# One dst tile of x in five attention batches: fetched row by row from SP, with indices in registers

**Profile.** The page is one execution under the profiler, slowest core; times in us unless marked ns, Lnnn a source line. Parts: engine busy times, 40 slices in busy tenths (PEclk is TensorE's granted clock), DMA queues, the critical chain, the costliest instruction groups (busy, mean ns, idle before and its releaser), DMA issues. The chain is left out here.

```text
span 2262.7 us, 29369 instructions
## 1 busy us (share of the span) xinstructions
PE 1367.9 (60%) x7723; PEld 1051.0 (46%) x7723; DVE 1377.2 (61%) x6021; ACT 890.3 (39%) x2454; POOL 1764.2 (78%) x1425
## 2 busy tenths in 40 slices
PE   2466666666676662533333333229999999995670
PEld 1344444444444442533333333226777777774550
DVE  4366455555565553866656565547798888885440
ACT  3557553222222221322222222217766666663450
POOL 7777777777777776888888888877778888888783
PEclk9788767888878886555555555559999999997885
DMA  8945444444444454865666666546756666655499
GB/s 313 357 100 110 89 84 106 109 97 105 96 109 109 98 146 87 243 186 154 168 173 162 178 159 181 115 85 183 194 130 125 128 118 115 138 112 97 65 190 188
DMA packets 307940, 322.63 MB, mean 143 GB/s; under 512 B 210786, under 2 KB 215144, under 8 KB 307778
## 3 DMA queue, kind: packets, MB, share of 16 engines
q1 hardware_dynamic: 177986, 229.54, 30.3%
q0 software_dynamic: 115088, 65.25, 25.3%
q10 hardware_dynamic: 14704, 26.00, 3.5%
HBM read 175.74 MB, written 144.91 MB: 142 GB/s over the span
## 5 line engine op out<-in xcount | busy, mean ns | idle before, releaser
L1047 PE MATMUL bank<-parts,same 128*128 128x64 f32 x980 | 220.5, 422 | 413.3 <-DVE same L669 413.3
L488 POOL DMA_INDIRECT places<-in_x,places x352 | 342.1, 972 | 108.7 <-issue 100.9
L1047 PEld LDWEIGHTS bank<-parts,same 128*128 128x128 f32 x980 | 212.8, 331 | 421.1 <-ACT parts L992 421.1
L499 POOL DMA_INDIRECT agg_sums<-sums,dst_row x196 | 315.1, 1608 | 65.1 <-issue 58.8
L499 POOL DMA_INDIRECT att_sums<-sums,sum_row x196 | 310.3, 1583 | 69.2 <-issue 58.2
L1146 PE MATMUL bank<-catT,w 128*128 128x512 f32 x490 | 259.4, 612 | 1.6 <-ACT catT L1011 1.4
L1159 PEld LDWEIGHTS bank<-w2r,gT 128*128 128x128 f32 x1568 | 208.3, 195 | 91.0 <-issue 82.8
L488 POOL DMA_INDIRECT big<-agg_sums,src_key x196 | 191.7, 978 | 62.1 <-issue 57.6
L488 POOL DMA_INDIRECT places<-att_sums,src_key x196 | 191.1, 975 | 62.0 <-issue 53.3
L685 DVE BATCH_NORM_STATS2 stats<-places 128x6 f32<-128x64 f32 x548 | 78.2, 212 | 247.2 <-DMA places<-in_x,places 247.1
L1089 PE MATMUL bank<-big 128*128 128x391 bf16 x392 | 155.6, 397 | 120.0 <-DVE big L757 117.3
(11 more groups left out here) (143 smaller groups left out, 3081.0 us busy)
## 6 DMA issues: line engine op xcount, KB each, us to landing
att_sums<-places SPq DMA_DIRECT2D x49, 552.5 KB
area<-att_sums SPq DMA_DIRECT2D x49, 544.0 KB, 4.7
agg_sums<-places SPq DMA_DIRECT2D x49, 520.0 KB, 2.9
key_row<-key_dram ACTq DMA_DIRECT2D x98, 256.0 KB, 4.7
x_dram<-area SPq DMA_DIRECT2D x49, 512.0 KB, 2.8
area<-x_dram SPq DMA_DIRECT2D x98, 256.0 KB, 4.7
area<-agg_sums SPq DMA_DIRECT2D x98, 256.0 KB, 4.1
area<-in_x SPq DMA_DIRECT2D x48, 512.0 KB, 3.5
```

What stands on the lines that cost most here:

```text
L488: pool.indirect_dma_start(out=to, out_offset=None, in_=table, in_offset=bass.IndirectOffsetOnAxis(ap=row, axis=0)).then_inc(s, 16)
L499: pool.indirect_dma_start(out=table, out_offset=bass.IndirectOffsetOnAxis(ap=row_of(j), axis=0), in_=values[:, j, :], in_offset=None, comp ...
L1047: ins = T.matmul(to[:, i * width:(i + 1) * width], same[b % 2][:, pieces(j) + i * P:pieces(j) + (i + 1) * P], values[:, j, :], start=(j == ...
```

**Starting point.**

- median of three runs: 2268.79 us
- the profiled execution, its own time: 2264.72 us
- its span: 2262.7 us
- GpSimd busy: 1764.2 us (78%)
- VectorE busy: 1377.2 us (61%)
- TensorE busy: 1367.9 us (60%)
- ScalarE busy: 890.3 us (39%)
- granted TensorE clock, mean: 0.76
- DMA packets: 307,940

**Reference program.**

```python
h = relu(layernorm(x))
# attention: rows = src, cols = dst, 4 heads of 16
q, k, v = h[src] @ Wq, h[dst] @ Wk, h[dst] @ Wv
e_att = exp(clip(sum_per_head(q * k), -10, 10))
out = segment_sum(e_att / (segment_sum(e_att, src)[src] + 1e-8) * v, src)
x = x + out
h = relu(layernorm(x))
# network: mean of h over the edges of a node, twice
h1 = relu(mean_over_dst(h[src]) @ W1l + b1 + h @ W1r)
x = x + mean_over_dst(h1[src]) @ W2l + b2 + h1 @ W2r
```

**Modification.** In batches 15, 23, 31, 39 and 47 the last dst tile of x no longer comes by a gather. SP loads each of its 128 indices from SBUF into a register and issues a DMA of one row of 256 bytes, 16 rows in each of the rounds 0 to 39, into one of two tiles in a free place. VectorE and ScalarE wait for that tile as well, and read it in place of the eighth tile of the batch.

```diff
+BY_SP = range(15, 15+8*5, 8)
+SP_ROWS = P // 8
+assert BY_SP[0] > LATE and BY_SP[-1] < ROUNDS and SP_ROWS * BY_SP.step == P
...
+        at += R8 * D
+        x_tile = [free[:, at + n * D:at + (n + 1) * D] for n in range(2)]
...
-            return x_pair[i % NB], got_x[i % NB], (i // NB + 1 - elsewhere) * 128
+            without = len([e for e in BY_SP if e <= i and e % NB == i % NB])
+            return x_pair[i % NB], got_x[i % NB], (i // NB + 1 - elsewhere) * 128 - without * 16
+
+        def tiles_of(i):
+            tiles = [pair_of(i)[0][:, n // 2, n % 2, :] for n in range(2 * TILES)]
+            if i in BY_SP:
+                tiles[-1] = x_tile[BY_SP.index(i) % 2]
+            return tiles
+
+        def tile_landed(i):
+            return got_tile[BY_SP.index(i) % 2], 16 * P * (BY_SP.index(i) // 2 + 1)
...
+            def rows_of_x(c):
+                t, part = divmod(c, BY_SP.step)
+                if t >= len(BY_SP):
+                    return
+                if c == 0:
+                    sp.wait_ge(x_rows_ready, 2)
+                for p in range(part * SP_ROWS, (part + 1) * SP_ROWS):
+                    row = sp.value_load(x_rows[p:p + 1, BY_SP[t], 2 * TILES - 1:2 * TILES], min_val=0, max_val=N - 1)
+                    sp.dma_start(x_tile[t % 2][p:p + 1, :], x[bass.ds(row, 1), :]).then_inc(got_tile[t % 2], 16)
...
                 if 0 <= c - FIND_FROM + 1 < FINDS:
                     load_lo_row(c - FIND_FROM + 1)
+                rows_of_x(c)
...
-                gather_x(i)
+                gather_x(i, range(2 * TILES - (i in BY_SP)))
...
-                    ins = V.bn_stats(stats[:, r, :], of[:, r, :])
+                    ins = V.bn_stats(stats[:, r, :], of[r])
...
                 dve.wait_ge(landed_of, landed)
-                pair = pair.rearrange("p j e d -> p (j e) d")
-                statistics(pair, 2 * TILES, True)
+                if i in BY_SP:
+                    dve.wait_ge(*tile_landed(i))
+                statistics(tiles_of(i), 2 * TILES, True)
...
                 act.wait_ge(landed_of, landed)
+                if i in BY_SP:
+                    act.wait_ge(*tile_landed(i))
...
-                        ins = A.activation(h_pair[:, j, e, :], pair[:, j, e, :], ACT.Relu,
+                        ins = A.activation(h_pair[:, j, e, :], tiles_of(i)[2 * j + e], ACT.Relu,
```

More of the change, by code:

```diff
@@ L187, in gnn_kernel @@
         b2all = free[:, at:at + R8 * D]
-        assert at + R8 * D <= ROUNDS * TILES * D
+        at += R8 * D
+        x_tile = [free[:, at + n * D:at + (n + 1) * D] for n in range(2)]
+        assert at + 2 * D <= ROUNDS * TILES * D
         key_row = two(sb, "key_row", [P, TILES * P])
@@ L268, in gnn_kernel @@
         waits_met = sem("waits_met")
+        got_tile = two(sem, "got_x_tile")
         got_early = [sem(f"got_x_early{n}") for n in range(len(EARLY))]
@@ L813, in _ @@
                 dve.wait_ge(rstd_ready, b)
-                deviations(x1_e[:], TILES)
+                deviations([x1_e[:, r, :] for r in range(TILES)], TILES)
                 link(V.scalar_tensor_tensor(out=ssq[:, 0:TILES], in0=ssq2[:, 0:TILES], scalar=D * EPS, in1=diff[:, 0:TILES], op0=ALU.add, op1=ALU.add))
@@ L825, in node_statistics @@
                 dve.wait_ge(rstd_ready, OUT + s)
-                statistics(xa[s % NX], R8, True)
+                statistics([xa[s % NX][:, r, :] for r in range(R8)], R8, True)
             def node_norm(s):
```

**Forecast.** The prediction took GpSimd's chain of indirect DMAs to set the pace where the change acts: 2268.8 us less 6.4 us for five gathers gives 2262.4 us. It predicted 2262.5 us, range 2256 to 2288 us.

**Outcome.** New time over old: 1.108, so slower.

The changed kernel takes 2508.75 us, the median of four runs (2506.01 to 2511.67), against 2266.44 us before (the three runs told above and one of 2260.69 us): a ratio of 1.108, with a 95% interval of 1.1062 to 1.1098. It is 242 us slower.

What follows compares the result with a forecast made beforehand.

Steps and rivals of the forecast that it cites:

- The pace is set by GpSimd, and five gathers are worth 6.4 us at the end.: Attention part, 250 to 850 us: GpSimd issues indirect DMAs back to back; five gathers fewer at 1.28 us save 6.4 us.
- A row costs 0.55 to 0.7 us of SP's time, about 10 us a round, which fits.: SP's steady rounds: register load plus one-row DMA estimated at 0.55 to 0.7 us, against 15.9 us of waiting a round.
- SP enters its rounds late, at 87 us, and must be at round 20 near 350 us, which allows 0.7 us a row.: SP's start to round 20, where VectorE needs low bytes: 13 us a round, 2 already used, leaves 0.7 us a row.
- If a row costs 0.9 us, the kernel ends near 2297 us.: Strongest contrary case: SP reaches round 20 at 413 us, some 60 us late; chance of over 0.3% slower 0.28.
- the 25 us that were reckoned: At round 20, in the 0.9 us case: batches in flight absorb perhaps 25 of SP's some 60 us lateness.
- The fetched tiles land in time.: End of the attention part: SP's last row is fetched about nine batches before it ends; no waiting time was added.

**Why the prediction was wrong.**

The cause of the 242 us is that SP, which had room, ran out of it: a row fetched through a register took 1.28 us of its time, sixteen rows and the round's other DMAs took 22.2 us, and the round that the kernel runs at was 17.8 us. (A round is SP's work beside one batch.) The row of low key bytes, which VectorE needs from round 20 on, stands in the same program behind those rows: it went out at 528.39 us, where the kernel before had it at 356.91 us, and all engines came to wait for it. With constant row numbers, which leave the register loads out and fetch wrong rows of x, the kernel with the same 640 row DMAs took 2256.56 us, 0.9963 of the kernel before.

- **The pace is set by GpSimd, and five gathers are worth 6.4 us at the end.** Right as a mechanism. With the row numbers put in as constants the attention part ended 7.1 us earlier, and the kernel gained 0.37% (0.23% to 0.51%).
- **A row costs 0.55 to 0.7 us of SP's time, about 10 us a round, which fits.** This is the step that failed. It was 1.28 us and 20 us. The register load and its arithmetic stood in no row, and the estimate took them for about a quarter to half a microsecond. By the medians of the trace the load took 0.50 us, the register operations and the check 0.24 us, the DMA's issue 0.26 us, and 0.28 us lay between them. The sum of the two halves would not have told it either: the loads alone took 0.62 us and the DMAs alone, with constant addresses, 0.33 us a row, and neither alone slowed the kernel (2256.82 us in one run with the loads alone). What they lack is 0.07 us of register work for the computed address and 0.22 us by which a load between DMA issues is slower than a load among loads.
- **SP enters its rounds late, at 87 us, and must be at round 20 near 350 us, which allows 0.7 us a row.** Right, and the useful part. The low-byte row went out at 356.91 us before. With eight rows in a round and two tiles in place of five (10.2 us for eight at the change's price) it went at 358.44 us and the time was 1.0001 of before; with sixteen it went at 528.39 us.
- **If a row costs 0.9 us, the kernel ends near 2297 us.** The right way to the loss, a late round 20 less what the batches in flight absorb. It counts one stall and no more, which would do at 0.9 us a row, where a round is 16.3 us and so under 17.8 us. (The range given ended at 2288 us, short even of this 2297 us.) At 1.28 us there were two parts. The first is the stall at round 20: the low-byte row was 171.5 us late, VectorE stood still for 169.4 us and GpSimd for 148.8 us, so the batches in flight absorbed about 20 us, near the 25 us that were reckoned. The second is the pace: from 528 us to 982 us SP made twenty rounds of 22.7 us, 4.9 us longer than 17.8 us each, 98 us in all. GpSimd's 20 other waits for the sums come to 257.5 - 148.8 = 109 us. Over the attention part, the idle time ahead of GpSimd's scatters grew from 69.2 to 318.6 us, 249.4 us; its gathers took 8.9 us less (7.3 us of work, 1.6 us of idle time) and its scatters 0.9 us more. That makes 241.4 us, and the part ended 241.5 us later.
- **The fetched tiles land in time.** The prediction's sum has no term for them. Not so: the first was awaited for 11.7 us, and the other deadlines were hidden by the earlier stop. With the low-byte row issued by ScalarE the kernel took 2405.77 us in one run, VectorE waited 133.1 us for the five tiles, and batch 47, the last of the five, began 137.1 us later than before: 640 rows at SP's price don't fit beside the attention part.

Putting eight loads ahead of their eight DMAs cut SP's round from 22.2 to 18.6 us before round 20 and from 22.7 to 19.1 us after it, and the time to 2359.43 us in one run, which again ties the loss to SP's round.

On the load itself, the Trainium skill says on the page "Runtime: NRT & Kernel Launch", section "Instruction fetch mechanics", that such a load takes about 200 ns for each register and is a round trip; it speaks of loads from HBM that the runtime puts around a kernel. This case's traces have 275 ns at the median from SBUF when other register work stands ahead of the load, somewhat above that figure, and 499 ns right behind a DMA issue, which is the number that counts here.

That leaves open what the load waits for behind a DMA issue. The runs show that the order of the instructions brings it about, and not the number of DMAs in flight over a round; they don't show the mechanism.

**What to carry to other kernels.**

- An idle queue is a budget by the round: count the whole program of that engine for one round at the measured price of each new instruction, against the round of the slowest engine, and start from where the queue stands when the loop begins. Below the budget the work was free here (2266.41 us with 256 rows); above it every engine paid.
- In a queue that works in program order, look for what stands behind the new work and who needs it. The late thing was a load that the change did not touch.
- Where indices must go through registers, load a group of them first and issue the DMAs after; measured here, 1.28 us a row became 1.07 us.

**What the runs showed of the hardware.**

- A register load from SBUF on SP took 499 ns at the median right behind a row DMA's issue, and 275 ns where other loads and their register operations stood ahead of it. The longest of each kernel took 1.2 to 1.8 us.
- A one-row DMA on SP cost 0.33 us of the queue with a constant address. Its issue took 263 ns behind a load and 228 ns in a group of eight, plus 66 to 71 ns of register work for a computed address.
- Two costs on one queue were not additive: 0.62 us for the load part and 0.33 us for the DMA part made 1.28 us when they alternated. In groups of eight they took 1.07 us, near their sum with the 0.07 us of register work for the address.
- 640 DMAs of 256 bytes, beside GpSimd's gathers and scatters, left the scatters' mean as it was (1580 ns with constant rows, 1583 ns before).
